# A GNN edge loop: three of every 32 row gathers done by TensorE with one-hots

### What does this kernel compute?

```python
edge_index = jnp.stack([src, dst])          # 106250 edges, sorted by dst; 6250 nodes, 128 channels
h = jnp.maximum(_layernorm(x, axis=-1), 0.0)
# first block
xi, xj = h[dst], h[src]
msg = jnp.concatenate([xi, xj - xi], axis=-1) @ W.T + b
agg = jax.ops.segment_max(msg, dst, num_segments=6250)
x = x + jax.nn.relu(jnp.where(jnp.isfinite(agg), agg, 0.0))
# second block
h = jnp.maximum(_layernorm(x, axis=-1), 0.0)
agg = jax.ops.segment_sum(edge_attr, dst, num_segments=6250)
y = jax.nn.relu(jnp.concatenate([h, agg, u[batch]], axis=1) @ W1 + b1)
x = x + jax.nn.relu(y @ W2 + b2) @ W3 + b3
```

### What does the change do?

From round 2 on, the last step of three of the four chunks is not gathered by DMA. B is split once into three bf16 parts whose sum is exact. For each round the 384 `src` names of these three steps are spread over all partitions in PSUM by a matmul; one-hots of 49 node tiles x 384 columns are built, 35 by ScalarE (Abs, then Relu over five at once) and 14 by VectorE, and 147 bf16 matmuls sum the picked rows, channels by edges. ScalarE copies them out, TensorE turns them, and the maximum reads them from PSUM. The loops of GpSimd and of the DMA queue on SyncE are written out, the gathers take their indices straight from `src_t`, and the stores of `run_rows` move from ScalarE's queue to SyncE's. Tiles share memory with others that are not in use. The diff, cut to its core:

```diff
 LAST_PIECES = [(0, 4), (4, 7), (7, 8)]
+FIRST = 2
+ON_PE = 3
+BY_ACT, BY_DVE = 5, 2
...
         oh_lo = sb("oh_lo", [P, SLOTS, CHUNK, P], BF16)
         oh_hi = sb("oh_hi", [P, SLOTS, CHUNK, NT], BF16)
-        z = sb("z", [P, GROUP, D])
-        smT = sb("smT", [P, GROUP, P])
+
+        PE_TILES = STEPS // CHUNK
+        B_parts = [tiles4[:, 0:NT * D // 2].bitcast(BF16).rearrange("p (t d) -> p t d", t=NT),
+                   AB[:, :, D // 2:D].bitcast(BF16), AB[:, :, 0:D // 2].bitcast(BF16)]
+        rest = [edges[:, GROUP * D * m:GROUP * D * (m + 1)].rearrange("p (j d) -> p j d", j=GROUP) for m in range(2)]
+        EPICK = ON_PE * P
+        one_hot = edges[:].bitcast(BF16).rearrange("p (r e) -> p r e", e=EPICK)
+        oh_act = [one_hot[:, BY_ACT * r:BY_ACT * (r + 1), :] for r in range(2)]
+        oh_dve = [one_hot[:, 2 * BY_ACT + r, :] for r in range(2 * BY_DVE)]
+        PERIOD = BY_ACT + BY_DVE
...
+        pGT = [pM[:, q, 0:EPICK] for q in range(2)]
+        pG = [pM[:, 2 + q, 0:EPICK] for q in range(2)]
+        names = [pT[:, q, 0:EPICK] for q in range(2)]
...
+            def load_attr(i, s):
                 k0 = i * (SLOTS * CHUNK) + s * CHUNK
-
-                if later(i):
+                n_last = max(0, min(CHUNK, LAST - k0))
+
+                if i:
                     sp.wait_ge(sum_done[s], i)
-            for i in peeled(sp, whole):
+                sp.dma_start(att[0:MAINP, s], attr_view[0:MAINP, k0:k0 + CHUNK, :]).then_inc(attr_in[s], 16)
+                sp.dma_start(att[MAINP:LASTP, s], attr_view[MAINP:LASTP, k0:k0 + CHUNK, :]).then_inc(attr_in[s], 16)
+                k0, n_last = (k0, n_last) if n_last else (0, 1)
+                sp.dma_start(att[LASTP:P, s, 0:n_last], attr_last[:, k0:k0 + n_last, :]).then_inc(attr_in[s], 16)
...
+            def load_names(i):
+                if i > FIRST:
+                    sp.wait_ge(names_ready, i - FIRST)
+                sp.dma_start(names_row[:], pe_names[(i + 1) * SLOTS - ON_PE:(i + 1) * SLOTS, :]
+                             .rearrange("(a r) e -> a (r e)", a=1)).then_inc(names_in, 16)
+
+            def store_rows(i, s):
+                sp.wait_ge(max_done[s], i + 1)
+                sp.wait_ge(sum_done[s], i + 1)
+                k0 = i * (SLOTS * CHUNK) + s * CHUNK
+                sp.dma_start(run_view[:, k0:k0 + CHUNK, :], run[:, s]).then_inc(rows_out[s], 16)
+
+            for s in range(SLOTS):
+                load_attr(0, s)
+            sp.wait_ge(pe_names_out, 16)
...
+            for i in range(LOOPS - 1):
                 for s in range(SLOTS):
-                    load_attr(i, s, i * (SLOTS * CHUNK) + s * CHUNK, CHUNK)
-
-            for s in range(SLOTS):
-                k0 = whole * SLOTS * CHUNK + s * CHUNK
-                n_last = max(0, min(CHUNK, LAST - k0))
-                load_attr(whole, s, k0 if n_last else 0, n_last or 1)
-            with sp.Fori(whole + 1, LOOPS) as i:
-                for s in range(SLOTS):
-                    load_attr(i, s, 0, 1)
+                    store_rows(i, s)
+                    load_attr(i + 1, s)
+                if i + FIRST + 1 < LOOPS:
+                    load_names(i + FIRST + 1)
+            for s in range(SLOTS - 1):
+                store_rows(LOOPS - 1, s)
...
+            pool.wait_ge(src_in, 48)
+
             def gather(i, s, signals):
-                pool.wait_ge(idx_ready[s], i + 1)
-
-                if later(i):
+
+                if i:
                     pool.wait_ge(max_done[s], i)
 
                 pool.nop(nofuse=True)
-                for j in range(CHUNK):
+                k0 = i * (SLOTS * CHUNK) + s * CHUNK
+                for j in range(CHUNK if i < FIRST or s < SLOTS - ON_PE else CHUNK - 1):
                     pool.indirect_dma_start(
                         gat[:, s, j, :], None, B_rows,
-                        bass.IndirectOffsetOnAxis(ap=idx[:, s, j:j + 1], axis=0)).then_inc(signals[j], 16)
-
-            for i in peeled(pool, LOOPS - 1):
+                        bass.IndirectOffsetOnAxis(ap=src_t[:, k0 + j:k0 + j + 1], axis=0)).then_inc(signals[j], 16)
+
+            for i in range(LOOPS):
                 for s in range(SLOTS):
-                    gather(i, s, [gathered[s]] * CHUNK)
-
-            for s in range(SLOTS):
-                gather(LOOPS - 1, s, [gathered[s]] * CHUNK if s < SLOTS - 1 else last_gathered)
+                    gather(i, s, [gathered[s]] * CHUNK if (i, s) != (LOOPS - 1, SLOTS - 1) else last_gathered)
 
 
...
+            def split1(g):
+
+                ts = slice(g * GROUP, (g + 1) * GROUP)
+                act.activation(B_parts[0][:, ts, :], AB[:, ts, 0:D], ACT.Copy).then_inc(part1_ready, 1)
+
+            def split2(g):
+                ts = slice(g * GROUP, (g + 1) * GROUP)
+                act.wait_ge(rest_ready, g + 1)
+                act.activation(B_parts[1][:, ts, :], rest[g % 2], ACT.Copy).then_inc(part2_ready, 1)
+
+            for h in range(2):
+                act.wait_ge(b_out[h], 16 * NG)
+            split1(0)
+            for g in range(NG):
+                if g + 1 < NG:
+                    split1(g + 1)
+                split2(g)
+
+            def take_picked(i, q):
+
+                act.wait_ge(picked[q], turn_of(i, q))
+                act.activation(gT, pGT[q], ACT.Copy).then_inc(gT_ready, 1)
+
+            def one_hots(i, q, p):
+
+                n = (i - FIRST) * (NT // PERIOD) + p
+                r = (q * (NT // PERIOD) + p) % 2
+                if since(i, FIRST + 1) or p > 1:
+                    act.wait_ge(oh_act_used, n - 1)
+                for k in range(BY_ACT):
+                    t = p * PERIOD + k
+                    ins = act.activation(oh_act[r][:, k, :], names_sb, ACT.Abs, bias=node_neg[:, t:t + 1])
+                ins.then_inc(oh_far, 1)
+                act.wait_ge(oh_far, n + 1)
+                act.activation(oh_act[r], oh_act[r], ACT.Relu, bias=ones[:, 0:1], scale=-1.0
+                               ).then_inc(oh_act_ready, 1)
+
+            act.wait_ge(node_ready, 2)
+            act.wait_ge(parts_ready, NG)
+            for i, q in pe_loops(act):
+                act.wait_ge(names_ready, i - FIRST + 1)
+                act.activation(names_sb, names[q], ACT.Copy).then_inc(names_taken, 1)
+                act.wait_ge(names_taken, i - FIRST + 1)
+                for p in range(NT // PERIOD):
+                    one_hots(i, q, p)
+                    if p == 0 and since(i, FIRST + 1):
+                        take_picked(i - 1, 1 - q)
...
+            def histogram(i, s):
+                pe.wait_ge(onehots[s], i * 2 + 2)
+                for j in range(CHUNK):
+                    mm = pe.matmul(pH[:, 0:NT], oh_lo[:, s, j, :], oh_hi[:, s, j, :], start=False, stop=False,
+                                   skip_group_check=True)
+                mm.then_inc(counted[s], 1)
+
+            def turn_picked(i, q):
+
+                pe.wait_ge(gT_ready, i - FIRST + 1)
+                if not (isinstance(i, int) and i < 2 * FIRST):
+                    pe.wait_ge(max_done[SLOTS - 1], i - 1)
+                for m in range(ON_PE):
+                    mm = pe.transpose(pG[q][:, m * P:(m + 1) * P], gT[:, m * P:(m + 1) * P], ident[:])
+                mm.then_inc(pe_gathered[q], 1)
+
+            for h in range(2):
+                pe.wait_ge(a_taken[h], NG)
+                pe.wait_ge(b_taken[h], NG)
+            pe.wait_ge(parts_ready, NG)
+            def broadcast_names(i, q):
+                pe.wait_ge(names_in, (i - FIRST) * 16 + 16)
+                pe.matmul(names[q], ones[0:1, :], names_row[:], start=True, stop=True).then_inc(names_ready, 1)
+
+            broadcast_names(FIRST, 0)
+            for i, q in pe_loops(pe):
+                if since(i, FIRST + 2):
+                    pe.wait_ge(gT_ready, i - FIRST - 1)
+                for t in range(NT):
+                    p, k = divmod(t, PERIOD)
+                    n = (i - FIRST) * (NT // PERIOD) + p
+                    if k == 0:
+                        pe.wait_ge(oh_act_ready, n + 1)
+                    elif k >= BY_ACT:
+                        pe.wait_ge(oh_dve_ready, n * BY_DVE + k - BY_ACT + 1)
+                    if k < BY_ACT:
+                        hot = oh_act[(q * (NT // PERIOD) + p) % 2][:, k, :]
+                    else:
+                        hot = oh_dve[((q * (NT // PERIOD) + p) * BY_DVE + k - BY_ACT) % (2 * BY_DVE)]
+                    for part in range(3):
+                        mm = pe.matmul(pGT[q], B_parts[part][:, t, :], hot,
+                                       start=(t == 0 and part == 0), stop=(t == NT - 1 and part == 2))
+                    if k == BY_ACT - 1:
+                        mm.then_inc(oh_act_used, 1)
+                    elif t == NT - 1:
+                        mm.then_inc(picked[q], 1)
+                    elif k >= BY_ACT:
+                        mm.then_inc(oh_dve_used, 1)
+                    if t < SLOTS:
```

(199 more changed lines are left out.)

22 lines of the change are left out of this document (7 added, 15 removed).

### Where does the old version spend its time?

One profiled execution on the slowest core, in us unless ns is written; L12 is line 12 of the kernel. 1 busy time (PEld: TensorE's weight loads), 2 busy tenths in 40 slices (PEclk: granted clock), 3 DMA queues, 4 the chain that ended last, 5 costly groups with the idle time before them and its releaser, 6 DMA issues.

```text
span 1205.8 us, 11494 instructions
## 1 busy us (share of the span) xinstructions
PE 150.9 (13%) x1383; PEld 111.4 (9%) x1387; DVE 709.3 (59%) x2220; ACT 98.2 (8%) x308; POOL 883.9 (73%) x906
## 2 busy tenths in 40 slices
PE   6400000000000000000000000000000000000388
PEld 6300000000000000000000000000000000000255
DVE  7665565555645666456655565555555655556475
ACT  4400000000000000000000000000000000000275
POOL 4677777777777777777777777777777777776672
PEclk9855555555555555555555555555555555555599
DMA  7556565666666665666566656756565666664253
GB/s 203 153 161 208 192 211 206 209 208 207 209 208 207 209 208 196 218 211 208 180 210 234 209 164 213 244 175 208 192 241 173 208 208 208 208 207 178 79 150 102
DMA packets 82209, 235.92 MB, mean 196 GB/s; under 512 B 20433, under 2 KB 40273, under 8 KB 69010
## 3 DMA queue, kind: packets, MB, share of 16 engines
q10 hardware_dynamic: 15408, 109.19, 21.8%
q1 hardware_dynamic: 37714, 65.30, 20.6%
q0 software_dynamic: 29072, 61.27, 16.7%
HBM read 120.08 MB, written 115.60 MB: 195 GB/s over the span
## 4 chain that ended last, share of the span: by engine, by line
POOL 69%; issue 24%; PE 2%; DMA 2%; DVE 1%; SPq 1%; POOLq 1%; ACT 0%; ACTq 0%; DVEq 0%
POOL ring L406 66%; POOL ring L438 3%; SPq L326 1%; DVE stats L758 0%; PE pO L712 0%; POOLq L404 0%; PE pM L690 0%; PE pH L700 0%; PE pM L691 0%; DMA w<-L_gnn_W_dram 0%; DMA ring<-B_rows,idx 0%; DMA ring<-run_rows,end_i 0%; DMA B_rows<-AB 0%; DMA fix<-run_rows,fix_i 0%; DMA run_rows<-fix,fix_i 0%
## 5 line engine op out<-in xcount | busy, mean ns | idle before, releaser
L406 POOL DMA_INDIRECT ring<-B_rows,idx x832 | 819.8, 985 | 265.2 <-issue 253.3
L884 DVE SCALAR_TENSOR_TENSOR ring<-ring,drop 128x128 f32<-128x128 f32 x832 | 287.6, 346 | 432.2 <-DMA ring<-B_rows,idx 431.4
L896 DVE SCALAR_TENSOR_TENSOR ring<-ring,keep 128x128 f32<-128x128 f32 x832 | 286.4, 344 | 0.0
L644 PE MATMUL pH<-oh_hi,oh_lo 128*128 128x49 bf16 x832 | 53.5, 219 | 1005.3 <-DVE oh_hi L863 1005.3
L644 PEld LDWEIGHTS pH<-oh_hi,oh_lo 128*128 128x128 bf16 x832 | 39.7, 117 | 1019.2 <-DVE oh_hi L863 1019.2
L859 DVE TENSOR_TENSOR oh_lo<-pO,lo_b 128x1024 bf16<-128x1024 f32 x104 | 126.6, 1217 | 4.7 <-issue 4.7
L502 ACT ACTIVATE idx<-src_t 128x8 int32 (+1 forms) x100 | 20.9, 209 | 1004.2 <-DVE ring L896 1004.2
L438 POOL DMA_INDIRECT ring<-run_rows,end_i x49 | 48.1, 981 | 16.9 <-issue 14.6
L863 DVE TENSOR_TENSOR oh_hi<-pO,hi_b 128x392 bf16<-128x392 f32 x104 | 57.6, 554 | 0.0
L616 PE MATMUL pM<-w0T,AB 128*128 128x128 f32 x196 | 25.7, 285 | 5.2 <-ACT AB L462 4.8
L616 PEld LDWEIGHTS pM<-w0T,AB 128*128 128x128 f32 x196 | 23.8, 198 | 7.1 <-ACT AB L462 6.0
(11 more groups left out here) (119 smaller groups left out, 187.5 us busy)
## 6 DMA issues: line engine op xcount, KB each, us to landing
run_rows<-ring ACTq DMA_DIRECT2D x103, 1024.0 KB, 6.6
ring<-edge_attr_dram SPq DMA_DIRECT2D x104, 448.0 KB
ring<-B_rows,idx POOLq DMA_INDIRECT x832, 2.5
ring<-edge_attr_dram SPq DMA_DIRECT2D x104, 60.0 KB
X<-x_dram SPq DMA_DIRECT2D x6, 448.0 KB, 6.6
B_rows<-AB SPq DMA_DIRECT2D x7, 256.0 KB, 2.8
out_dram<-ring SPq DMA_DIRECT2D x7, 256.0 KB, 2.8
B_rows<-AB SPq DMA_DIRECT2D x7, 192.0 KB, 3.0
```

Of the source, the lines that this page charges most:

```text
L406: pool.indirect_dma_start(gat[:, s, j, :], None, B_rows, bass.IndirectOffsetOnAxis(ap=idx[:, s, j:j + 1], axis=0)).then_inc(signals[j], 16)
L644: mm = pe.matmul(pH[:, 0:NT], oh_lo[:, s, j, :], oh_hi[:, s, j, :], start=False, stop=False, skip_group_check=True)
L884: ins = dve.scalar_tensor_tensor(out=to[:, 0:D], in0=was[:, 0:D], scalar=drop[:, bass.ds(k0 + j, 1)], in1=gat[:, s, j, :], op0=ALU.add, op ...
L896: ins = dve.scalar_tensor_tensor(out=to[:, D:2 * D], in0=was[:, D:2 * D], scalar=keep[:, bass.ds(k0 + j, 1)], in1=att[:, s, j, :], op0=ALU ...
```

### What were the times without the change?

| what | us |
|---|---|
| median of three runs | 1210.59 (1208.87 to 1211.15) |
| the profiled execution: its own time / its span | 1207.57 / 1205.8 |
| busy: GpSimd (POOL) | 883.9 |
| busy: VectorE (DVE) | 709.3 |
| busy: TensorE (PE) | 150.9 |
| busy: ScalarE (ACT) | 98.2 |

### What was expected?

The prediction took GpSimd's gathers to bound the edge loop: 1210.6 - 91 (72 gathers) + 10 (split of B) + 5 (handshakes) + 3 (more VectorE work) = 1138 us, range 1112 to 1180.

### Faster or slower?

New time over old: 0.9444, so faster.

The changed kernel takes 1142.78 us (median of four runs, 1140.9 to 1143.25) against 1210.28 us (four runs) for the kernel before: the ratio is 0.9444, 95% interval 0.9433 to 0.9456. The span of the profiled execution fell from 1205.8 to 1141.0 us.

The account below looks back on a forecast made before the run.

Parts of the forecast that it names:

- GpSimd's pace times 72 gathers, 91 us: Edge loop: GpSimd sets the pace; three gathers fewer in each of 24 rounds, at 1.27 us each, take 91 us off.
- The picks fit beside it: Edge loop, per round: ScalarE 29 to 34 us, VectorE 31, TensorE 25 to 30, all below GpSimd's 36.8 us.
- a TensorE that stays at half clock: Edge loop: matmuls take a round to 48 + 3 us against 40.6, about 1460 us in all; chance of slower 0.11.
- 5 us for the handshakes: Edge loop: handshakes of the picks (four VectorE one-hot buffers, names copied after ScalarE's last period) add 5 us in all.
- 3 us for more VectorE work beside the gathers: Edge loop: more VectorE work running beside GpSimd's gathers may add 3 us.
- 10 us for the split of B: Beside the first gathers: fourteen VectorE passes of 896 columns, an estimated 13 us, charge GpSimd 10 us.
- the 18 us of allowances for handshakes, split and contention: Whole kernel: the charges added to the forecast, 5 us handshakes, 10 us split of B, 3 us more VectorE work.

### Why the prediction held in its total, and which steps of it missed

The kernel took 1142.78 us where 1138 was forecast, with a range of 1112 to 1180. Point by point:

**GpSimd's pace times 72 gathers, 91 us: right.** The edge loop was paced by GpSimd, one indirect gather every 1.27 us, and the change takes 72 of 832 away. With 72 gathers simply left out and nothing put in their place, the kernel took 1121.4 us, 90 below the same kernel with all of them (1211.62 us). That is the main cause of the gain. The same pace, 126 gathers in 160 us, stands in the middle of the changed kernel.

**The picks fit beside it: right.** The one-hots and the matmuls were forecast to stay below GpSimd's 36.8 us a round. ScalarE was put at 29 to 34 us a round and measures 32 to 33: 35 Abs near 0.52 us each (five in 2.62 us), seven Relu of 1.90 us, and copies. TensorE was put at 0.17 to 0.2 us a matmul; three follow each other in 0.49 us, 0.163 us each, in the stretches of full clock, and the mean granted clock there is 0.94, between the levels of 2.4 and 1.2 GHz but near the upper. It had been 0.50, the lower level, while TensorE was busy 8.23 of 160 us; now it is busy 126.3. The Trainium skill, "TensorE: Matmul & The Clock Gate", Part 1, has the gate follow how busy the engine has been, with just these two levels; the trace agrees. So the forecast of a loss, a TensorE that stays at half clock, did not come. VectorE is busy 136 of 160 us, 31 us a round as forecast.

**5 us for the handshakes and 3 us for more VectorE work beside the gathers: wrong in place and size.** In the middle of the loop both are zero: the gathers start 1.265 us apart, as before. VectorE's work did slow gathers, but at the ends of the loop, and by 22 us more than before.

**10 us for the split of B: mis-sized.** Five gathers under its passes, which work out the three bf16 parts of B, start 1.6 to 2.1 us apart and lose 3.4 us together. The forecast had scaled the long pass over AB, which held one gather for 6.82 us, to the fourteen short ones. The fourteen VectorE passes did put off VectorE's first round from 59.9 to 76.2 us, but GpSimd was not waiting for it.

**What was missed: VectorE's written-out rounds, the largest loss.** The change puts VectorE's rounds 0 to 3, 24 and 25 down as straight code where before only rounds 0 and 25 were, and in straight code VectorE's running maxima and sums follow each other with nothing between: sixteen steps for the eight gathered rows of a chunk, a burst of some 4.3 us. In 22 of the 24 chunks so written the last gather that began in the burst was held until it ended: one of 4.25 us instead of 0.94 began 0.85 us into a burst that ended 3.4 us later. Held gathers outside the split and the pass over AB cost 32.7 us in the changed kernel and 10.5 in the kernel before, and 19.6 of the 22 us more lie in the four rounds newly written out. The stretch from the first gather to the last shrank by 66.8 us where 91 were due; these 22 us and the 3.4 of the split are that gap, to about 1 us. With one empty instruction ahead of each of these VectorE steps the changed kernel took 1113.21 us, 29.6 less, all its new work kept. The kernel before, with all of VectorE's rounds written out, took 1350.76 us, and with the same empty instructions 1199.89 us. With two of the changed kernel's written-out rounds put back into the loop it took 1135.87 us.

**The tail, not in the sum.** From the last gather to the end it is 97.9 us, before 96.1. The next gather, which fetches the carried rows, starts 8.1 us behind the last edge gather, where it was 6.5.

So: 1210.3 - 91 + 22 (held gathers) + 3.4 (split) + 1.8 (tail) = 1146.5, against 1142.8 measured. Of the 3.7 us left, 2.7 are that the two profiled executions lie 64.8 us apart and the medians 67.5; the rest is in the other gathers. The total lay close to the forecast by luck: the 18 us of allowances for handshakes, split and contention stood in, by size and not by cause, for a loss that was not seen, though the kernel before had it in its trace, in gathers of 2.05 to 2.84 us in its first and last rounds alone.

**Two SBUF inputs.** The 6.68 us pass over AB has two inputs in SBUF, and a gather beside it took 6.82 us; the running maxima and sums have two as well. The Trainium skill, "SBUF — State Buffer", section "Who interferes with whom", says that a VectorE instruction with two SBUF inputs contends with a GpSimd instruction that reads SBUF, and calls the pair of ports that the two engines share an exclusive lock. The traces agree in kind, also where one input is not in SBUF: in the chunks of the changed kernel whose last maximum reads its row from PSUM, the held gather ended 0.29 to 0.31 us after the burst, in the others 0.81 to 0.83, which is two steps of 0.26 us later. They differ in extent: in a written-out burst the gather is held not for one instruction of 0.35 us but over up to thirteen steps, and an empty instruction between steps, which leaves their pitch in these rounds at 0.26 us, ends it.

Open stays what inside the engines makes the difference: the runs show that an empty instruction that takes the wait is enough, not whether it is the break or the separate wait that does it. That the shared ports are the reason is argued from the inputs, not shown by a run of its own. Open stays also why the gathers that begin earlier in a burst go free. The 1350.76 and the 1199.89 us are single runs. The second is 12 us below the looped kernel before (1211.56 us), and its span 7.7 us below (1198.1 against 1205.8 us), where the seven held gathers account for 10.5. The 29.6 us of the changed kernel rest on four executions of each kernel.

### What carries over to other kernels?

When a queue on GpSimd paces a kernel as here, taking gathers from it pays its pace per gather, and work on the three other engines rode free while each stayed below the round of the pacing engine. Before writing a VectorE loop out, look at the GpSimd gathers that overlap its bursts: if they lengthen only in rounds that stand as straight code, try an empty instruction that carries the wait ahead of each two-input step. A forecast whose total is right may still rest on the wrong terms; compare the spacing of the pacing instructions stretch by stretch.

### What was not expected of the hardware?

- The same VectorE steps at the same pitch of 0.26 us cost the kernel before 139 us more as straight code (1350.76 against 1211.56 us): in 103 of 104 chunks one gather is held, for 2.5 us on average instead of 0.94.
- Adding 1664 empty instructions to that kernel made it 151 us shorter (1199.89 us).
- Straight code on GpSimd and SyncE made no difference (ratio 1.0001, 0.9992 to 1.0011).
